# A two-layer graph network: where the first phase keeps its 1/sqrt factors and its edges' second product

### What does this kernel compute?

```python
def layer0(h, row, col, ...):                    # row = src, col = dst
    Wh = h @ W + b
    sim = dot(Wh[row], Wh[col]) / max(|Wh[row]| * |Wh[col]|, 1e-8)
    # the edge's weight times relu(sim), and -relu(-sim), summed over the edges of a node
    prop_pos, prop_neg = segment_sum(base * relu(+-sim) * Wh[col], row)
    return scale * (c0 * prop_pos + c1 * prop_neg + c2 * Wh)
def layer1(x, row, col, edge_feat, ...):
    h = silu(concat(x[row], x[col], edge_feat) @ We1.T + be1)
    agg = segment_sum(silu(h @ We2.T + be2), row)
    return silu(concat(x, agg) @ Wn1.T + bn1) @ Wn2.T + bn2
x = layernorm(x + layer0(x, ...))
out = layernorm(x + layer1(x, ...))
```

### What does the change do?

The last Newton step writes the factor into columns of the PSUM bank `p_z` (`roots_at`) and no longer to `ry`; the three large multiplications by it (`x1d`, `od`, and `msgl` by way of `factor`) and one small one (`dot`) read it there. `p_z` becomes VectorE's own bank in the first phase, so the edges' second product goes into `p_e`, the bank of `dense_z`, and three waits keep the two apart. The second phase passes `ry` and stays as it was.

```diff
@@ TensorE, body_a
                     last_mm.then_inc(a_xt_ps, 1)
+                wait(pe, a_y, least(i, GROUPS))
                 dense_z(k, steps[0])
...
-                    with_row(p_z, xt[0], z_w[:, :], ROW_Z).then_inc(a_wh_ps, 1)
+                    wait(pe, zd_set, least(chunk_no(k, steps[0], 1) + 1, CHUNKS))
+                    with_row(p_e, xt[0], z_w[:, :], ROW_Z).then_inc(a_wh_ps, 1)
                 dense_o(k, steps[0])
 
                 if len(steps) > 1:
+                    wait(pe, a_y, least(i + 1, GROUPS))
                     dense_z(k, steps[1])
@@ ScalarE, body_a
-                    nc.scalar.copy(y_all[:, grp(i), :].rearrange("p g f -> p (g f)"), p_z[:, :]).then_inc(a_y, 1)
+                    nc.scalar.copy(y_all[:, grp(i), :].rearrange("p g f -> p (g f)"), p_e[:, :]).then_inc(a_y, 1)
@@ VectorE
-            def rsqrt_step(ch, k, n):
+            def rsqrt_step(ch, k, n, to):
...
-                    ins = STT(y, w, 0.5632793307304382, y, ALU.add, ALU.mult)
+                    ins = STT(to[:, 0:n], w, 0.5632793307304382, y, ALU.add, ALU.mult)
...
+            roots_at, factor = p_z, p_z[:, 2 * NE + 2 * R:2 * NE + 2 * R + G]
...
-                    TT(r8(x1d[(EARLY + c) % 2]), r8(zd[(EARLY + c) % 2]), bc(ry[:, V1], F), ALU.mult).then_inc(x1d_set, 1)
+                    TT(r8(x1d[(EARLY + c) % 2]), r8(zd[(EARLY + c) % 2]), bc(roots_at[:, V1], F), ALU.mult).then_inc(x1d_set, 1)
...
-                    TT(r8(od), r8(vd[(EARLY + c - 5) % 2]), bc(ry[:, V2], F), ALU.mult).then_inc(od_set, 1)
+                    TT(r8(od), r8(vd[(EARLY + c - 5) % 2]), bc(roots_at[:, V2], F), ALU.mult).then_inc(od_set, 1)
...
-                        rsqrt_step(ch, n, NE + 2 * R)
+                        rsqrt_step(ch, n, NE + 2 * R, roots_at)
...
-                    t = ch.mark(TT(dot[1 - q][:, :], dot[1 - q][:, :], ry[:, 0:G], ALU.mult))
+                    t = ch.mark(TT(dot[1 - q][:, :], dot[1 - q][:, :], roots_at[:, 0:G], ALU.mult))
...
-                    t = ch.mark(TT(sc1[:, :], sc1[:, :], edge[:, grp(i - 1), EF], ALU.mult))
+                    t = ch.mark(TT(factor, sc1[:, :], edge[:, grp(i - 1), EF], ALU.mult))
...
-                    TT(msgl[:, :, 0:F], wd[1 - q][:, :, :], bc(sc1[:, :], F), ALU.mult).then_inc(a_msg, 1)
+                    TT(msgl[:, :, 0:F], wd[1 - q][:, :, :], bc(factor, F), ALU.mult).then_inc(a_msg, 1)
```

More of the change, by code:

```diff
@@ L1290, in body_b @@
                     ch.need(variances(ch, slice(0, NE)))
-                    rsqrt_step(ch, 0, NE)
+                    rsqrt_step(ch, 0, NE, ry)
                 if live(i - 3):
@@ L1296, in body_b @@
                 if roots:
-                    rsqrt_step(ch, 1, NE)
-                    rsqrt_step(ch, 2, NE)
+                    rsqrt_step(ch, 1, NE, ry)
+                    rsqrt_step(ch, 2, NE, ry)
                 if live(i - 3):
@@ L1302, in body_b @@
                 if roots:
-                    rsqrt_step(ch, 3, NE)
+                    rsqrt_step(ch, 3, NE, ry)
                 if live(i):
@@ L1311, in body_b @@
                     for n in range(4, ROOT_STEPS):
-                        rsqrt_step(ch, n, NE)
+                        rsqrt_step(ch, n, NE, ry)
                     ch.need(ch.root)
```

### What did one profiled run look like?

One profiled execution on the slowest core, in us unless ns is written; L12 is line 12 of the kernel. 1 busy time (PEld: TensorE's weight loads), 2 busy tenths in 40 slices (PEclk: granted clock), 3 DMA queues, 4 the chain that ended last, 5 costly groups with the idle time before them and its releaser, 6 DMA issues. The chain is left out here.

```text
span 1568.8 us, 30100 instructions
## 1 busy us (share of the span) xinstructions
PE 1056.7 (67%) x6217; PEld 799.9 (51%) x6217; DVE 1098.6 (70%) x3621; ACT 719.9 (46%) x1524; POOL 1186.2 (76%) x1190
## 2 busy tenths in 40 slices
PE   0114666788777878686877777727777777776772
PEld 0103445667566766575766666524445444444541
DVE  7776766788867767677777776737777766666662
ACT  2003444666555646464655555414554444444341
POOL 7777777677777777777777777757777777777776
PEclk9999999999999989898999998859999998888886
DMA  7985544333333333333333333222111111111110
GB/s 171 368 327 158 160 137 142 97 104 99 102 83 100 99 87 105 83 97 88 98 92 94 93 99 81 73 50 43 39 41 37 38 38 35 37 32 37 33 26 20
DMA packets 130382, 146.67 MB, mean 93 GB/s; under 512 B 77396, under 2 KB 80097, under 8 KB 130118
## 3 DMA queue, kind: packets, MB, share of 16 engines
q1 hardware_dynamic: 78128, 77.98, 16.6%
q0 software_dynamic: 37632, 41.31, 12.1%
q10 hardware_dynamic: 14486, 25.90, 4.4%
HBM read 65.11 MB, written 80.48 MB: 93 GB/s over the span
## 5 line engine op out<-in xcount | busy, mean ns | idle before, releaser
L459 POOL DMA_INDIRECT prop_sums<-sm,sum_at x196 | 200.4, 1022 | 67.7 <-issue 57.0
L455 POOL DMA_INDIRECT xg<-in_x_dram,src_at x196 | 195.1, 995 | 66.8 <-issue 57.6
L455 POOL DMA_INDIRECT y_all<-in_x_dram,dst_i x196 | 193.3, 986 | 59.6 <-issue 59.6
L455 POOL DMA_INDIRECT xg<-edge_rows,edge_at x196 | 191.2, 976 | 59.7 <-issue 59.4
L579 PE MATMUL p_t<-x1t,wt 128*128 128x512 f32 x196 | 109.6, 641 | 99.4 <-ACT x1t L769 99.4
L667 PE MATMUL p_w<-xt,wt 128*128 128x512 f32 x98 | 67.9, 782 | 101.2 <-ACT xt L899 101.2
L455 POOL DMA_INDIRECT xg<-prop_sums,dst_at x100 | 101.7, 1017 | 32.1 <-issue 31.8
L760 ACT ACTIVATE sqd<-p_e 128x512 f32<-128x512 f32 x98 | 58.5, 597 | 142.7 <-PE p_e L545 92.5
L463 POOL DMA_INDIRECT out_dram<-sm,out_at x100 | 100.6, 1006 | 30.5 <-issue 29.9
L455 POOL DMA_INDIRECT zd<-prop_sums,dst_at x96 | 100.7, 1049 | 29.3 <-issue 29.3
L545 PEld LDWEIGHTS p_e<-z_w,xdt 128*128 128x128 f32 x784 | 116.5, 213 | 5.4
(11 more groups left out here) (241 smaller groups left out, 3090.7 us busy)
## 6 DMA issues: line engine op xcount, KB each, us to landing
prop_sums<-y_all SPq DMA_DIRECT2D x49, 512.0 KB, 6.1
xd<-in_x_dram SPq DMA_DIRECT2D x98, 256.0 KB
out_dram<-od ACTq DMA_DIRECT2D x98, 256.0 KB
edge_rows<-y_all SPq DMA_DIRECT2D x14, 686.0 KB, 4.3
prop_sorted<-sm SPq DMA_DIRECT2D x49, 128.0 KB
xd<-prop_sorted SPq DMA_DIRECT2D x25, 128.0 KB, 2.2
y_all<-in_x_dram,dst_i POOLq DMA_INDIRECT x196, 3.8
xg<-in_x_dram,src_at POOLq DMA_INDIRECT x196
```

The source lines that it names most:

```text
L455: nc.gpsimd.indirect_dma_start(to, None, table, bass.IndirectOffsetOnAxis(ap=index, axis=0))\
L459: nc.gpsimd.indirect_dma_start(table, bass.IndirectOffsetOnAxis(ap=index, axis=0), of, None)\
```

### How long did it take before?

| what | before |
|---|---|
| time, median (range) | 1571.92 us (1570.53 to 1573.29) |
| profiled execution, its own time | 1570.61 us |
| its span | 1568.8 us |
| TensorE (PE) busy | 1056.7 us (67%), granted clock 0.911 of full |
| VectorE (DVE) busy | 1098.6 us (70%), 3621 instructions |
| ScalarE (ACT) busy | 719.9 us (46%) |
| GpSimd (POOL) busy | 1186.2 us (76%), 1190 instructions |
| first phase's indirect transfers: scatters, gathers of `x`, gathers of edge rows | 196 each, mean 1022, 995 and 976 ns |

### What was predicted before the run?

The prediction took GpSimd's transfers to bound the kernel where the change acts. It subtracted 20 us of removed holds, with nothing added for TensorE and ScalarE: 1572 - 20 = 1552 us, 8 times in 10 between 1545 and 1562.

### Faster or slower?

Run time went down by 1.1%.

The kernel took 1554.73 us after the change (median of 4, 1552.48 to 1556.82) against 1572.06 before (median of 4): a ratio of 0.989, 95% interval 0.987 to 0.991, about 17 us less. The profiled execution has a span of 1551.8 us where that of before had 1568.8.

The account below looks back on a forecast made before the run.

Parts of the forecast that it names:

- GpSimd bounds the kernel there, with only issue between its transfers: From 560 to 1000 us: GpSimd's transfers follow each other with about 0.3 us of issue, twelve a group, about 15.5 us.
- The holds cost 22 us, worked out as 37 ns for each of 588 transfers: First phase: all-SBUF VectorE operations delay transfer starts; gathers average 977 ns against 940 undisturbed, about 22 us over 588 transfers.
- The small two-input steps of the 1/sqrt stay and keep 2 to 3 of the 22 us: First phase's 1/sqrt: small all-SBUF steps remain, so only 19 to 20 of about 22 us count as won.
- The early stretch gives nothing: Earlier stretch, where GpSimd waits for the early chunks: no gain was counted there.
- The shared bank adds nothing, since TensorE sits idle for 5.5 us before each group: Two-chunk groups: the second chunk's first product waits 0.62 us for the copy of `y`, within 5.5 us idle; adds nothing.

### Why was the prediction right?

The forecast was 1552 us, within 1545 to 1562; the kernel took 1554.73, 17 us less than before.

The main cause: GpSimd's indirect transfers set the pace of the first phase, and one that began while VectorE multiplied two SBUF inputs was held until that multiplication was nearly done. The hold follows what is left of the product: for the 64 transfers before that began 0.05 to 0.5 us into one of the two large products, it was the time left less 0.13 us in the median (0.05 to 0.13). With the factor in PSUM they are not held. The 588 transfers of the loop fell from 586.7 to 564.5 us, 22.2 us in all, and the second phase started 16.2 us earlier. Four runs bear it out:

- with the edges' second product in the shared bank, but the factors left in SBUF, the kernel took 1575.85 us, 0.18% more than before: none of the gain comes from the bank or the order;
- with one of the two large products back on an SBUF factor it took 1564.66 us, and only that product held transfers;
- one needless product of two SBUF tiles for each chunk cost 8.4 us (1563.10), and brought back 33 transfers of over 1.1 us; the same product with one input in PSUM cost 4.2 us (1558.94) and brought back none. Where GpSimd waits for almost nothing, 500 transfers took 7.5 us longer with the first and 1.6 us with the second.

Point by point:

- "GpSimd bounds the kernel there, with only issue between its transfers": right from about 370 us to 1000 us. In the 500 transfers there the shorter transfers became time one for one: they are 19.1 us shorter, and the stretch went from 651.6 to 632.5 us.
- "The holds cost 22 us, worked out as 37 ns for each of 588 transfers": right in the sum, 22.2 us went away, and in part by luck: the 37 ns are the mean excess of one kind, the edge-row gathers, over a single free transfer, taken for all three kinds. These gathers fell by 32 ns, gathers of `x` by 38, scatters by 44.
- "The small two-input steps of the 1/sqrt stay and keep 2 to 3 of the 22 us": this step failed. They keep nothing that can be told: the transfers that began in any of these small steps were 0.8 us longer in all before and 0.6 us after. A row of before could have told it: a transfer that began at 713.96 us, with 0.60 us left of the 0.69 us product, was 0.48 us longer than the 0.97 us of a free scatter, so the last 0.12 us of a product hold nothing. Steps of 0.19 us have hardly any time left to hold with, and the 0.41 us message products held 18 transfers for only 0.06 us each.
- "The early stretch gives nothing": right. There 4.2 us of gathers were saved and waited away again: the wait for the first group's copies grew from 5.25 to 11.47 us.
- Missing in the sum: about 5 us of waits. Three groups near the start now wait about 1.1 us each for VectorE's sums, where 0.3 us of issue was usual, and a second wait for copies grew by 0.5 us: 2.8 us, not seen where the transfers are as long as before. The loop began 1.06 us later and the wait at the end of the phase is 6.23 us where it was 4.66; these two also show with the shared bank alone (1.13 us later, 5.93 us), so faster transfers are not needed for them, and their cause stays open. The 5 us made up for the 2 to 3 us wrongly kept: two errors with opposite signs, and that 1552 came so near is in part luck.
- "The shared bank adds nothing, since TensorE sits idle for 5.5 us before each group": the 5.5 us were those of one group. From 560 to 1000 us before, TensorE waited for edge rows ahead of 13 of 28 groups, 47.6 us in all:

```profile
PE p_t L604 <- DMA xg<-edge_rows,edge_at: 47.6, 13, 5.9
```

After, it waited 33.1 us in that stretch for edge rows, and 1.3 us in all for the copy of `y`, so the added wait is small even so. But the bank was not free: with it alone the kernel was 2.8 us slower (0.07 to 0.29%), its transfers 1.9 us longer and the phase's last wait 1.3 us; what shifts these stays open.

The Trainium skill has this rule in "SBUF — State Buffer", section "Who interferes with whom": a VectorE instruction with two SBUF inputs contends with a GpSimd instruction that reads SBUF, because its second input comes over a read interface that the two engines share, and one with at most one SBUF input, outside the two-port modes, does not.

### What carries over to other kernels?

Where GpSimd's indirect transfers set the pace, look at the transfers that begin inside VectorE's longest instructions with two SBUF inputs; the spread of their durations (0.94 us free, up to 1.58 us held) shows the cost before anything is changed. Putting one input in PSUM cost VectorE nothing (0.69 us either way here), and only the long instructions are worth it. Count the transfers that begin inside an instruction, not the instructions, and take off the waits that a faster engine runs into: of 22.2 us of shorter transfers, 17 were left.

### What was not expected of the hardware?

The hold has an allowance of about 0.13 us: products of 0.41 us hardly hold a transfer (0.06 us in the mean), steps of 0.19 us not measurably, products of 0.69 us by up to 0.64 us. VectorE loses little by it: in the kernel before, a product that held a transfer took 0.68 to 0.69 us, like the free one after. It is kept back in its turn only where the transfer came first: 13 of the 196 large products took 0.70 to 0.77 us, and in each a transfer began within 0.04 us of its start, was not held, and the product ended 0.72 us after the transfer's start. After the change none took more than 0.69 us. One of the 13:

```profile
647.11 0.77 DVE L1134 TENSOR_TENSOR x1d<-zd,ry 128x512 f32<-128x512 f32 x1 [0.24 <-DVE ry L1121]
647.15 0.94 POOL L455 DMA_INDIRECT xg<-edge_rows,edge_at  x1 [0.30 <-issue]
```

Reductions of 0.67 us, with one input in SBUF, hold nothing either: 85 transfers that began in the chunks' two reductions before were 0.1 us longer in all.
